# Attention product chain: one running product against two, two score sums in one column group against two, and another order of TensorE's matmuls

**Profiler page.** How to read it: one execution, slowest core, us unless ns; L and a number is a source line. 1 busy time by engine, 2 the same in 40 slices (tenths; PEclk the granted TensorE clock), 3 DMA queues, 4 the chain that set the end, 5 groups by cost and what they waited for, 6 DMA issues and landing times. The chain is left out here.

```text
span 8267.3 us, 108173 instructions
## 1 busy us (share of the span) xinstructions
PE 6191.8 (75%) x25869; PEld 2449.2 (30%) x25869; DVE 6088.4 (74%) x6423; ACT 4350.6 (53%) x5646; POOL 4366.8 (53%) x2208
## 2 busy tenths in 40 slices
PE   1111078888888888888888888888888888887778
PEld 1110023333333333333333333333333333332455
DVE  4333078888888888888888888888888888887444
ACT  3333056666666656665556566655666665665111
POOL 1112156666666666666666666666666666665000
PEclk6555589999999999999999999999999999999666
DMA  6668544444444444444444444444444444444010
GB/s 153 171 172 200 183 150 144 143 143 143 143 142 141 142 141 141 141 143 143 142 143 143 143 143 142 143 143 142 144 142 144 142 143 143 146 142 145 24 26 20
DMA packets 303734, 1141.52 MB, mean 138 GB/s; under 512 B 36909, under 2 KB 67860, under 8 KB 288468
## 3 DMA queue, kind: packets, MB, share of 16 engines
q1 hardware_dynamic: 302932, 1132.57, 47.2%
HBM read 796.23 MB, written 343.39 MB: 138 GB/s over the span
## 5 line engine op out<-in xcount | busy, mean ns | idle before, releaser
L974 DVE SCALAR_TENSOR_TENSOR f_prod<-f_slots,f_prod 128x768 f32<-128x768 f32 x5184 | 4918.2, 956 | 1105.6 <-PE f_slots L779 707.0
L779 PE MATMUL f_slots<-f_wq,f_wk 108*128 108x384 f16 x13828 | 3172.5, 334 | 765.5 <-DVE f_prod L974 598.7
L1005 POOL TENSOR_TENSOR f_expo<-f_expo,f_last 128x768 f32<-128x768 f32 x865 | 1574.0, 1820 | 2313.8 <-ACT f_last L876 2313.8
L779 PEld LDWEIGHTS f_slots<-f_wq,f_wk 108*128 108x128 f16 x13828 | 1068.1, 98 | 3252.5 <-DVE f_prod L974 1595.3
L1011 POOL TENSOR_TENSOR f_prod<-f_prod,f_expo 128x768 f32<-128x768 f32 x864 | 1568.6, 1815 | 68.4 <-DVE f_prod L974 68.4
L791 PE MATMUL f_av_ps<-f_pow,f_vv 128*17 128x384 f32 x3456 | 1441.6, 499 | 4.1 <-ACT f_pow L887 4.1
L872 ACT ACTIVATE f_prod<-f_slots 128x768 f32<-128x768 f32 x865 | 701.7, 811 | 1371.2 <-PE f_slots L779 1371.2
L868 ACT ACTIVATE f_expo<-f_slots 128x768 f32<-128x768 f32 x865 | 701.8, 811 | 1189.6 <-PE f_slots L776 1189.5
L776 PE MATMUL f_slots<-f_ex 98*128 98x384 f16 x5190 | 1050.5, 341 | 180.2 <-DMA f_wk<-s_feat 99.0
L883 ACT ACTIVATE f_pow<-f_prod,f_r 128x768 f32<-128x768 f32 x864 | 801.3, 927 | 45.4 <-POOL f_prod L1011 45.4
L994 POOL TENSOR_TENSOR f_uu<-f_uu,f_vb 128x1152 f32<-128x1152 f32 x297 | 781.9, 2633 | 71.9 <-DMA f_vb<-s_ktrig 50.3
(11 more groups left out here) (130 smaller groups left out, 2930.6 us busy)
## 6 DMA issues: line engine op xcount, KB each, us to landing
f_wq<-s_feat SPq DMA_DIRECT2D x195, 648.0 KB
f_wk<-s_feat SPq DMA_DIRECT2D x195, 648.0 KB
s_feat<-f_part SPq DMA_DIRECT2D x396, 288.0 KB, 2.7
f_uu<-s_qtrig SPq DMA_DIRECT2D x301, 216.0 KB
f_vb<-s_qtrig SPq DMA_DIRECT2D x301, 216.0 KB
f_uu<-s_ktrig SPq DMA_DIRECT2D x297, 216.0 KB
f_vb<-s_ktrig SPq DMA_DIRECT2D x297, 216.0 KB
f_odd<-s_qpows SPq DMA_DIRECT2D x66, 576.0 KB
```

The source lines that it names most:

```text
L779: mm = nc.tensor.matmul(slots[:, slot, k, 0:QC], wk[:, par, what, kt], wq[:, par, what, q], start=True, stop=True)
L974: nc.vector.scalar_tensor_tensor(prod[:, w % RING], slots[:, place % 3, :, 0:QC], GNORM, prod[:, w % RING], ALU.mult, ALU.mult).then_inc(c ...
L1005: nc.gpsimd.tensor_tensor(expo[:, w % RING], expo[:, w % RING], last[:], ALU.mult).then_inc(joined, 1)
```

**Timings so far.**

| what | before |
| --- | --- |
| median of 3 runs | 8269.01 us (8263.76 to 8271.77) |
| the profiled execution | 8269.14 us, span 8267.3 us |
| PE busy | 6191.8 us (75%) |
| DVE busy | 6088.4 us (74%) |
| ACT busy | 4350.6 us (53%) |
| POOL busy | 4366.8 us (53%) |
| mean granted clock of PE | 0.888 of full speed |
| granted clock from 3000 to 5000 us | 0.97 of full speed |

**Task.**

```python
diff = q[:, :, :, None, :] - k[:, :, None, :, :]
s = where(abs(diff) < 1e-8, R, sin(R * diff) / diff)
score = jnp.prod(s, axis=-1)              # product over the 16 dimensions
a4 = score ** 4
attn = a4 / (sum(a4, axis=-1) + 1e-6)
out = einsum('bhqk,bhkd->bhqd', attn, v)
```

**Patch.**

- The chain's six multiplications go in turn to `f_prod` and to `f_expo` (which already holds the exponential times the last pair). A multiplication waits for the one two before it instead of the one before it; the second of a unit also waits for POOL's join of that unit.
- The two `weigh` matmuls of a unit write to partitions 0 to 16 and 32 to 48 of `f_av_ps` and are issued one behind the other, except in the units where a sum of 9 tiles ends between them (three in 27). ACT copies one half of a finished sum, and DVE then adds the other half to it (`add_sums`, six in 27 units).
- PE's order in a unit is exponent, c0, c1, weigh, weigh, first pair, c2, job, c3, last pair, c4, job, c5. Before it was c0, exponent, c1, c2 and job, weigh, first pair, c3 and job, c4, last pair and weigh, c5.
- On ACT the order of a unit's instructions stays, written out. DVE's `split_rest` moves from behind the third multiplication to behind the sixth.

```diff
-CHAIN = {0: 1, 2: 2, 3: 3, 5: 4, 6: 5, 8: 6}
-AHEAD = {1: "exponent", 4: 0, 7: PAIRS - 1}
+CHAIN = (1, 2, 3, 4, 5, 6)
+CHAIN_SLOTS, AHEAD_SLOT = (0, 2), 1
+LANES = 32
...
+                    def chain_fill(j, w, c):
+
+                        at = MULS * (STEP * j + w) + c
+                        if not (type(at) is int and at < 2):
+                            pe.wait_ge(chained, at - 1)
+                        pair_fill(w, CHAIN[c], CHAIN_SLOTS[c % 2]).then_inc(chain_filled, 1)
...
-                        nc.tensor.matmul(av_ps[0:VW, 0:QC], vv[:, par, tile, :], pow4[:, w % RING, k, :],
-                                         start=(tile == 0), stop=(tile == KT - 1)).then_inc(weighed, 1)
+                        nc.tensor.matmul(av_ps[LANES * k:LANES * k + VW, 0:QC], vv[:, par, tile, :], pow4[:, w % RING, k, :],
+                                         start=(tile < 2), stop=(tile >= KT - 2)).then_inc(weighed, 1)
...
+                            pe.wait_ge(last_copied, u + 1)
+                            exponent_fill(ahead)
+                            chain_fill(j, w, 0)
+                            chain_fill(j, w, 1)
+                            if sums:
+                                weigh(j, w - 2, 0)
+                                if not edge:
+                                    weigh(j, w - 2, 1)
+                            pe.wait_ge(exped, u + 2)
+                            pair_fill(ahead, 0, AHEAD_SLOT).then_inc(first_filled, 1)
+                            chain_fill(j, w, 2)
+                            job_part(j, w, 0)
+                            chain_fill(j, w, 3)
+                            pe.wait_ge(first_copied, u + 2)
+                            pair_fill(ahead, PAIRS - 1, AHEAD_SLOT).then_inc(last_filled, 1)
+                            chain_fill(j, w, 4)
+                            if sums and edge:
+                                weigh(j, w - 2, 1)
+                            job_part(j, w, 1)
+                            chain_fill(j, w, 5)
...
+                    def add_sums(j, w, k):
...
+                        dve.wait_ge(half_out, 2 * NQ * j + group + 1)
+                        nc.vector.tensor_tensor(sums[:, ring, :], av_ps[LANES:LANES + VW, 0:QC], sums[:, ring, :], ALU.add).then_inc(read_out, 1)
...
-                            for c, place in enumerate(CHAIN):
+                            for c in range(MULS):
                                 if c == 0:
                                     dve.wait_ge(first_copied, u + 1)
+                                elif c == 1:
+                                    dve.wait_ge(joined, u + 1)
                                 else:
-                                    dve.wait_ge(chained, MULS * u + c)
-                                dve.wait_ge(filled, fills_before(j, w) + place + 1)
-                                nc.vector.scalar_tensor_tensor(prod[:, w % RING], slots[:, place % 3, :, 0:QC], GNORM,
-                                                               prod[:, w % RING], ALU.mult, ALU.mult).then_inc(chained, 1)
+                                    dve.wait_ge(chained, MULS * u + c - 1)
+                                dve.wait_ge(chain_filled, MULS * u + c + 1)
+                                limb = (prod, expo)[c % 2][:, w % RING]
+                                nc.vector.scalar_tensor_tensor(limb, slots[:, CHAIN_SLOTS[c % 2], :, 0:QC], GNORM,
+                                                               limb, ALU.mult, ALU.mult).then_inc(chained, 1)
+                                if c == 1 and not (first and w < 3):
+                                    add_sums(j, w - 3, 1)
+                                if c == 3 and not (first and w < 2):
+                                    add_sums(j, w - 2, 0)
                                 if c == 5:
                                     for o, side, i in jobs_beside(w):
                                         exponent_job(2 * j + 1 + o, (1 + o) % 2, side, i)
-                                if c == 2 and w % EVERY == 2:
+                                if c == 5 and w % EVERY == 2:
                                     split_rest(j + 1, w // EVERY)
```

More of the change, by code:

```diff
@@ L61 @@
 MAGIC = 1.5 * 2.0 ** 23
-FILLS = 9
 RING = 3
@@ L484, in layernorm_root @@
     nc.scalar.activation(st[:, 4, :], st[:, 3, :], ACT.Sqrt).then_inc(rooted, 1)
-CHAIN = {0: 1, 2: 2, 3: 3, 5: 4, 6: 5, 8: 6}
-AHEAD = {1: "exponent", 4: 0, 7: PAIRS - 1}
+CHAIN = (1, 2, 3, 4, 5, 6)
 MULS = len(CHAIN)
-WEIGH_PLACES = (3, 7)
+CHAIN_SLOTS, AHEAD_SLOT = (0, 2), 1
+LANES = 32
 UNITS = STEP
@@ L533 @@
 EVENS = {0: 0, 5: 1}
-JOB_PLACES = (2, 5)
 def tile_of(g):
@@ L551, in evens_beside @@
     return [(o, EVENS[v])] if v in EVENS else []
-def fills_before(j, w):
-    return FILLS * (UNITS * j + w) + len(AHEAD)
 def fast_attention(nc, A, S):
@@ L596, in fast_attention @@
         multiplied, high, rest, evened = sem("f_multiplied"), sem("f_high"), sem("f_rest"), sem("f_evened")
-        filled, job_made, high_made, job_done = sem("f_filled"), sem("f_job_made"), sem("f_high_made"), sem("f_job_done")
+        chain_filled, exponent_filled, first_filled, last_filled = (sem("f_chain_filled"), sem("f_exponent_filled"),
+                                                                    sem("f_first_filled"), sem("f_last_filled"))
+        job_made, high_made, job_done = sem("f_job_made"), sem("f_high_made"), sem("f_job_done")
         first_copied, last_copied, exped = sem("f_first_copied"), sem("f_last_copied"), sem("f_exped")
@@ L601, in fast_attention @@
         read_out = sem("f_read_out")
[L603 to L617, removed]
+        half_out = sem("f_half_out")
         with nc.Block() as block:
@@ L667, in load_head @@
                         if not (type(m) is int and m == 0):
-                            sp.wait_ge(filled, fills_before(m - 1, STEP if par else SECOND + 1))
+                            sp.wait_ge(chain_filled, MULS * (STEP * (m - 1) + (STEP if par else SECOND + 1)))
                         feat = S["feat"][bass.ds(2 * (m + par) - par, 1)].rearrange("o s a f p n -> (o s) a f (p n)")
@@ L766, in exponent_part, with exponent_fill, pair_fill @@
                             mm.then_inc(job_made, 1)
-                    def fill(w, place, what):
+                    def exponent_fill(w):
                         for k in range(UT):
                             par, qc, tile = tile_of(UT * w + k)
[L772 to L781, removed]
+                            q, kt = slice(qc * QC, (qc + 1) * QC), slice(tile * P, (tile + 1) * P)
+                            for n, (a, b) in enumerate(((0, 0), (1, 0), (0, 1))):
+                                mm = nc.tensor.matmul(slots[:, AHEAD_SLOT, k, 0:QC], ex[:, par, 1, b, kt], ex[:, par, 0, a, q],
+                                                      start=(n == 0), stop=(n == 2))
+                        mm.then_inc(exponent_filled, 1)
+                    def pair_fill(w, pair, slot):
+                        for k in range(UT):
+                            par, qc, tile = tile_of(UT * w + k)
+                            q, kt = slice(qc * QC, (qc + 1) * QC), slice(tile * P, (tile + 1) * P)
+                            mm = nc.tensor.matmul(slots[:, slot, k, 0:QC], wk[:, par, pair, kt], wq[:, par, pair, q], start=True, stop=True)
+                        return mm
+                    def chain_fill(j, w, c):
[3 more added lines that the diff above has]
+                        pair_fill(w, CHAIN[c], CHAIN_SLOTS[c % 2]).then_inc(chain_filled, 1)
                     def weigh(j, w, k):
@@ L805, in head_ready, with job_part @@
                         pe.wait_ge(v_in[par], 16 * (m + 1))
+                    def job_part(j, w, k):
+                        for o, side, i in jobs_beside(w):
+                            exponent_part(2 * j + 1 + o, side, i, k)
                     def step(j, first):
                         for w in range(STEP):
[L809 to L823, removed]
@@ L825, in _ @@
-                    head_ready(0, 0, 0)
[L826 to L831, removed]
+                            u, ahead = STEP * j + w, (w + 1) % STEP
+                            sums = not (first and w < 2)
+                            edge = UT * (w - 2) % KT == KT - 1
@@ new lines, in step @@
+                            if w == SECOND - 1:
+                                head_ready(2 * j + 1, j, 1)
+                            if w == STEP - 1:
+                                head_ready(2 * j + 2, j + 1, 0)
+                            pe.wait_ge(last_copied, u + 1)
[6 more added lines that the diff above has]
+                                    weigh(j, w - 2, 1)
@@ L832, in _ @@
+                            job_part(j, w, 1)
+                            chain_fill(j, w, 5)
+                    head_ready(0, 0, 0)
+                    exponent_fill(0)
+                    pe.wait_ge(exped, 1)
```

(69 more changed lines are left out.)

**Effect.** Faster: a run takes 4.1% less time than it did.

| what | before | after |
| --- | --- | --- |
| median | 8266.39 us (4 runs, 8248.85 to 8271.77) | 7922.71 us (4 runs, 7911.24 to 7934.39) |
| the profiled execution | 8269.14 us, span 8267.3 us | 7921.47 us, span 7919.6 us |
| 3000 to 5000 us: multiplications, so units | 1580, 263.3 | 1667, 277.8 |
| length of a unit | 7.60 us | 7.20 us |
| DVE busy in it (overlaps counted once) | 6.34 us | 6.19 us |

The ratio is 0.9588, 95% interval 0.9568 to 0.9608: 344 us less. The 864 units at 0.40 us each give it all: from its first to its last multiplication the chain took 6562 us before and 6219 after, and all that lies outside it 1706 and 1701 us.

What follows compares the result with a forecast made beforehand. In attention DVE's chain was taken to set the pace, PE close behind, 7.60 us a unit. Terms -1.0 -0.4 +0.1 +0.3 +0.3 gave -0.7 us, times 864 units -605 us: 7660 us, range 7380 to 7980.

Steps and rivals of the forecast that it cites:

- The faster chain: DVE's multiplications in attention: about 0.88 us start to start instead of 1.04, at most 1.0 us a unit, summed as -1.0.
- the prediction's other terms: All but the -1.0 for DVE's chain: -0.4 for PE's order, +0.1 additions, +0.3 sum handover, +0.3 lost slack, a unit.
- The pace of 1.04 us for "dependent" multiplications: DVE's chain before, where PE keeps up: 14 multiplications taken as dependent in 14.58 us, 1.04 us each.
- DVE's additions of half sums: Work added on DVE by the change: about 0.1 us a unit, summed as +0.1.
- The handover of a sum of 9 tiles: PE's next weigh waits for ACT, then DVE, in six units of 27: 1 to 1.5 us each, +0.3 a unit.
- PE's order: PE's new order cuts part of the 0.8 us a unit DVE waits for PE, by perhaps 0.4, summed as -0.4.
- less slack everywhere: Second multiplication waits for POOL's join; PE, ACT and POOL have less slack at a shorter unit: +0.3 us a unit.
- the three terms on waits: Waits in a unit: +0.3 sum handover, -0.4 PE's order, +0.3 join wait and lost slack on PE, ACT and POOL.
- the waits of the slow chain: DVE's waits for PE in the kernel before, 0.8 us a unit, of which PE's new order should cut perhaps 0.4.
- The second multiplication's wait for POOL's join: Late join (1.82 us, after ACT's last copy) plus half-sum handover: over 1.5 us a unit, near 8400 us; slower 0.07.
- Two column groups for the two weigh matmuls: On PE, the weigh pair (0.75 us a matmul) overlaps partly, giving back 0.3 to 0.6 us of PE's unit.

**Why the prediction was right in direction and too large.**

The kernel went from 8266 to 7923 us, ratio 0.9588; the prediction said 7660 us, with a range of 7380 to 7980, so the measured time lies in the range, near its slow end. The main cause is the two running products: with them the six multiplications of a unit follow each other every 0.865 us where PE keeps up, not every 1.04 us in the mean, and with one running product put back alone the kernel took 8756 us, 833 us more than the changed kernel. This works only because PE was made able to feed the faster chain: the two products alone, on the kernel before, took 8153 us, a gain of 110 us; PE's old order put back alone in the changed kernel cost 634 us (8557 us), and one column group for the weighted sums put back alone cost 127 us (8050 us). These shares overlap and do not add up to 344 us. They hold what goes with each change, too: with one product back the granted clock of TensorE from 3000 to 5000 us was 0.89 and with the old order 0.90, against 0.93 in the changed kernel, and about 180 of the 634 us are DVE's `split_rest`, which then starts beside POOL's join more often and takes 2.2 us instead of 1.5.

Point by point, against a forecast of -0.7 us for each of 864 units of work (-605 us) and -0.40 measured:

- The faster chain, forecast at -1.0 us a unit. **This is the step that failed, in its size.** The prediction itself called 1.0 "at most", for six multiplications back to back, and then put all of it in the sum. Two parts are seen in the trace. The idle time behind the predecessor went, 0.46 us a unit (121 us over 263.3 units). The other part, the early start of 0.08 us, comes only to an instruction whose input is ready: 72% of the multiplications start before their predecessor ends (1196 of 1667), against 22% before. DVE's busy time, overlaps counted once, fell by 0.15 us a unit although the additions of half sums brought 0.12; these 0.27 us are mostly that overlap (half of six multiplications at 0.08 us, 0.24). Together with the 0.46 that is 0.73, not 1.0, and what is missing is nearly all of the 0.30 us by which the sum missed.
- That is the count of the kernel before against the changed one. One can count otherwise: with one running product put back the changed kernel lost 833 us, 0.96 us a unit and close to the 1.0, and the rest of the change without the two products lost 493 us, 0.57 a unit, where the prediction's other terms add up to 0.3. Which term is called wrong depends on the order of counting; that the terms were not independent, and were added as if they were, does not.
- The pace of 1.04 us for "dependent" multiplications was a mean: of 14, two begin a unit and start early. A dependent one takes 1.08 us from start to start (0.12 us behind its predecessor's end). For a whole unit the mean was right, so this cost the forecast nothing.
- DVE's additions of half sums, forecast at +0.1: 0.12 us (62 of 549 ns in 277.8 units). Right.
- The handover of a sum of 9 tiles (ACT copies one half, DVE adds the other, and only then may PE write the next sum), forecast at +0.3. With successive sums laid in other partitions, so that PE does not wait for the last one to be read, the kernel took 7698 us, 225 us less than the changed one, or 0.26 us a unit. Right in size and place.
- PE's order, forecast at -0.4, and less slack everywhere, at +0.3. With the handover the three terms on waits came to +0.2, and DVE's idle time ahead of its chain, without the wait for the predecessor, rose from 0.80 us a unit to 1.00 (0.96 of it behind PE's fills), so their sum came out right. That was luck, as the parts were not right: the two products alone on the kernel before raised this time to 1.39 us, and PE's old order put back in the changed kernel cost 634 us, 0.73 a unit, of which about 0.5 without the stretched `split_rest`. I had set the order's relief against the waits of the slow chain.
- The second multiplication's wait for POOL's join, which carried the warning that the time might end near 8400 us: in the changed kernel no idle time stands behind it, with the partitions changed 6.8 us in 2000, and 38 to 43 us in the two runs with PE's old order. What took the slack was another path: POOL late, so ACT's last copy late, so the exponent fill late, which the new order puts ahead of c0, a unit's first fill. That path is shown at two of the four places where it was seen (4.9 us of DVE's idle time in 27 units): with `split_rest` moved away from POOL's work the waits there fell from 1.2 and 1.0 to 0.35 us. At the other two the cause stays open.
- Two column groups for the two weigh matmuls, forecast to overlap partly and give back 0.3 to 0.6 us of PE's unit: a pair now holds PE for 0.76 us, as one matmul did, so they gave back 0.75 us, more than forecast, in the 24 units of 27 where both are issued together.
- Not in the prediction at all: the clock. TensorE's granted clock in the middle of the stage fell from 0.97 to 0.93. Of 26.5 us at the low level in every 27 units, 20.6 begin in the six units where a sum is handed over and PE stands still; at one such stop the matmuls behind it run at 1.2 GHz (a weigh pair took 1.46 us against 0.83). With the handover's wait taken away the clock was 0.96, so part of the 225 us may be clock. How much was not tried apart.

The 8050 us with one column group fit the same picture: what the two column groups are worth, 127 us, is what the pair frees on PE in ordinary units less what six handovers in 27 units cost.

**What to carry to other kernels.**

A chain of dependent instructions on one engine can be paid for twice, by the gap for its own semaphore and by the lost overlap of neighbours; two interleaved chains (two running products, or limbs) remove both, but only as far as the feeding engine keeps up, so price the gain by the share of instructions that will find their input ready and set the feeder's waits anew at the faster pace. When a result is handed from one engine over a second to a third before its buffer is free again, give the next result another buffer, if only other partitions of the same bank: here that was worth 225 us. Changes that each open room for the other are not to be judged one at a time: here the two running products alone gave 110 us, everything but them lost 493 us, and together they gained 344.

**What the runs showed of the hardware.**

- DVE starts an independent instruction about 0.08 us before the one ahead ends, and one that waits for it about 0.12 us after: 0.865 against 1.08 us from start to start for the same 128x768 multiplication from PSUM. The Trainium skill, page "VectorE: DVE Perf Modes", section "The DRAIN you can't avoid", states that a semaphore after each of a chain of copies costs nothing extra. Here waiting for the instruction two back instead of the one before saves 0.21 us each, so for this multiplication and this wait the measurement decides.
- Two fp32 matmuls with 128 rows and 17 columns each, in the column groups at partitions 0 and 32 of one bank, overlap wholly: 0.76 us for both against 0.75 for one. This agrees with the Trainium skill, page "TensorEngine Tiling (Array Packing)", section "Key Properties", by which tiles can run matmuls in parallel.
- DVE's `split_rest`, with both inputs in SBUF, and POOL's multiplications hold each other up: POOL's multiplication of the running product (complete) went from 1.82 to 2.92 us and its `f_evn` product (`even`) from 2.63 to 3.90 beside it, and the split from 1.35 to 1.70 us and more. With the split put back to its old place it overlapped neither of them, and complete took 1818 ns and the split 1349 ns on average. As the chain's multiplications, with one input in PSUM, ran beside complete all the same, they did not slow POOL. The Trainium skill, page "SBUF — State Buffer", section "SBUF: two separate sides", states that DVE with two SBUF inputs and GpSimd share a port pair as an exclusive lock; the trace agrees that one is stretched by about the other's remaining time: complete by 1.10 us when the split still ran for 1.25, `even` by 1.27 when it ran for 1.34.
- With the split beside POOL the changed kernel was still 112 us faster than with the split at its old place and apart from POOL's long products, so there the stretch cost less than the old place did.
